# A graph network in one launch: the end reordered with stores row by row, and the second tile of the last weight product made in the front

**Profiler page.** How to read it: one execution, slowest core, us unless ns; L and a number is a source line. 1 busy time by engine, 2 the same in 40 slices (tenths; PEclk the granted TensorE clock), 3 DMA queues, 4 the chain that set the end, 5 groups by cost and what they waited for, 6 DMA issues and landing times.

```text
span 295.2 us, 5764 instructions; the slowest of 8 cores (293.2 to 295.2 us)
## 1 busy us (share of the span) xinstructions
PE 263.1 (89%) x2088; PEld 177.7 (60%) x2088; DVE 224.4 (76%) x584; ACT 177.5 (60%) x382; POOL 140.3 (48%) x194
## 2 busy tenths in 40 slices
PE   0198999999999999999997899988999999997960
PEld 0166777777777778999665455453467544636420
DVE  0589999999999941895897998856984973477864
ACT  1467677667766694961769567755964522433443
POOL 3239678767775797717876962252001130014001
PEclk9999999999999999999999999999999999999996
DMA  7999665455544223006100000000000000000403
GB/s 178 324 276 253 195 214 211 142 162 209 194 152 143 63 90 136 3 0 227 63 1 2 1 2 0 1 2 0 1 2 0 2 0 0 2 0 2 142 1 142
DMA packets 7436, 26.13 MB, mean 89 GB/s; under 512 B 880, under 2 KB 1008, under 8 KB 5360
## 3 DMA queue, kind: packets, MB, share of 16 engines
q1 hardware_dynamic: 7408, 25.76, 26.8%
HBM read 23.66 MB, written 2.10 MB: 87 GB/s over the span
## 4 chain that ended last, share of the span: by engine, by line
PE 67%; DVE 18%; ACT 7%; DMA 3%; issue 3%; POOL 1%; DVEq 0%
PE bank L538 12%; PE bank L530 9%; PE bank L517 8%; PE bank L519 7%; PE bank L518 7%; PE bank L540 7%; PE bank L543 7%; PE bank L541 5%; DMA h_sb<-x_turned 3%; DVE arena L1891 2%; ACT arena L1196 1%; POOL y_f L2177 1%; ACT arena L1223 1%; DVE arena L1883 1%; ACT ws_hi L1069 1%
## 5 line engine op out<-in xcount | busy, mean ns | idle before, releaser
L538 PE MATMUL bank<-arena 128*128 128x512 f16 (+3 forms) x256 | 70.7, 302 | 0.6 <-DVE arena L1436 0.6
L530 PE MATMUL bank<-ident,y_f 128*128 128x128 f32 x256 | 40.1, 283 | 14.5 <-POOL y_f L2177 14.5
L540 PE MATMUL bank<-arena 128*128 128x384 f16 (+1 forms) x192 | 52.7, 274 | 0.0
L543 PE MATMUL bank<-arena 128*128 128x384 f16 (+1 forms) x192 | 52.7, 274 | 0.0
L541 PE MATMUL bank<-arena 128*128 128x128 f16 x256 | 49.6, 220 | 0.0
L1407 DVE TENSOR_REDUCE ss<-t_sb 128x8 f32<-128x1024 f32 x32 | 38.7, 1213 | 11.3 <-ACT t_sb L983 9.8
L1436 DVE TENSOR_TENSOR arena<-bank,arena 128x512 f16<-128x512 f32 x64 | 42.6, 683 | 5.3 <-ACT arena L994 5.3
L994 ACT ACTIVATE arena<-bank 128x512 f16<-128x512 f32 x64 | 38.0, 593 | 10.1 <-PE bank L530 10.0
L530 PEld LDWEIGHTS bank<-ident,y_f 128*128 128x128 f32 x256 | 31.0, 145 | 15.3 <-issue 13.5
L517 PE MATMUL bank<-arena 128*128 128x512 f16 (+1 forms) x100 | 31.2, 328 | 2.7 <-DVE arena L1883 1.6
L541 PEld LDWEIGHTS bank<-arena 128*128 128x128 f16 x256 | 25.2, 98 | 12.9 <-issue 0.7
(11 more groups left out here) (306 smaller groups left out, 652.4 us busy)
## 6 DMA issues: line engine op xcount, KB each, us to landing
h_sb<-x_turned SPq DMA_DIRECT2D x4, 1024.0 KB, 7.7
o_sb<-x_turned SPq DMA_DIRECT2D x3, 1024.0 KB, 6.9
t<-x_turned SPq DMA_DIRECT2D x3, 1024.0 KB, 5.7
wg_both<-x_turned SPq DMA_DIRECT2D x3, 1024.0 KB, 4.8
wl_both<-x_turned SPq DMA_DIRECT2D x3, 1024.0 KB, 4.9
arena<-x_own SPq DMA_DIRECT2D x2, 1024.0 KB, 7.5
o_sb<-L_gnn_W_grav SPq DMA_DIRECT2D x1, 1024.0 KB, 5.3
t<-L_gnn_W_lang SPq DMA_DIRECT2D x1, 1024.0 KB, 6.5
```

What stands on the lines that cost most here:

```text
L530: last = eng.transpose(XT_BANK[n % len(XT_BANK)][:, c], xn_f[:, b, c], ident[:, :])
L538: last = eng.matmul(S_BANK[t][:, r], hi[:, c], hi[:, r], start=first, stop=False)
L540: eng.matmul(S_BANK[t][:, off], hi[:, c], lo[:, off], start=False, stop=False)
L543: last = eng.matmul(S_BANK[t][:, off], lo[:, c], hi[:, off], start=False, stop=False)
```

**Old kernel.**

- time, median of 3 runs: 298.07 us (298.07 to 298.17)
- the profiled execution: 297.17 us in all, its slowest core's span 295.2 us
- spans of the 8 cores: 293.2 to 295.2 us, mean granted clock 0.984 to 0.991
- TensorE busy: 263.1 us, 89% of the span
- VectorE, ScalarE, GpSimd busy: 224.4, 177.5 and 140.3 us
- chain that ended last: PE 67%, DVE 18%, ACT 7%, DMA 3%, issue 3%, POOL 1%

**Reference program.**

```python
# layer 0: a graph of the 512 features, from all 64 rows
mean_sim = einsum('nbl,mbl->nm', x_norm, x_norm) / B          # 512 x 512
A = where(mask of the top 30% of each row, mean_sim, 0)
deg = A.sum(axis=0); dinv = rsqrt(deg)
An = dinv[:, None] * A * dinv[None, :]
out = einsum('sd,sbl->dbl', An, einsum('nbl,lo->nbo', xn, adj)) + bias0
# layers 1 and 2: one token matrix W = adj * adj
out = einsum('bnf,nm->bmf', x, W) + bias
# layer 3, per batch row: two 128 x 128 kernels over the tokens
z_l, z_g, v = h W_lang^T, h W_grav^T, h W_V^T
A_l = relu(zn zn^T) off the diagonal;  A_g = exp(-d2(z_g) / (2 sigma^2)) off the diagonal
K = w * (A_l * adj) / deg_l + (1 - w) * (A_g * adj) / deg_g
out = (K v) W_O^T
# behind each layer
x = (t - mean(t)) / sqrt(var(t) + 1e-5),   t = x + out
```

**Patch.**

- The second tile of M is made between the parts of the graph product, in bank 1 behind tile 0: its first half ahead of the high parts (`spread_high`), its second half between these and the low parts (`spread_low`). ScalarE and VectorE split it there (`first_product_hi(1)`, `first_product_rest(1)`). `WIDE_ORDER` loses one entry, and two tiles of M are left for the last layer.
- The logarithm of a layer norm reads the sum of squares directly, with the scale 1/N and the epsilon as a bias; VectorE's half variance is awaited by `refine` alone. h is kept divided by N, so that the row sums of the last layer are the means themselves; the last layer's `means` are gone, and its squares take `scale=-N` and the sum as bias. Two small tables of constants are set by GpSimd at the start.
- In the last layer, half of the first U product of group 1 goes ahead of the LANG grams, the turns of K trade places with a U product, and the K product of group 1 uses banks 1, 2, 6 and 7 in place of 1, 2, 1, 2. Some splits and squares of ScalarE and VectorE trade places, the third row of the end is squared ahead of the first root, and row 1 is written by ScalarE in place of GpSimd.
- Group 1 is stored in four transfers, one a row.

VectorE's queue at the graph product, before: L1784 are the sums, L1792 the means, L1717 the rests of the transformed rows, L1805 those of the biases.

The diff, without what only follows from it:

```diff
@@ -36,6 +36,9 @@
     K_SCALE = 2.0 ** 8
+
+    EPS_OF = [LN_EPS, LN_EPS * W1_SCALE ** 2, LN_EPS * W1_SCALE ** 4, LN_EPS]
+    RSTD_SCALE = [1.0, 1.0, 1.0 / N, float(N)]
...
@@ -384,8 +389,9 @@
         TWO = [bank[1], bank[2], bank[1], bank[2]]
+        LAST = [bank[1], bank[2], bank[6], bank[7]]
         MIX_BANK = {("A", 0): OWN, ("B", 0): OWN, ("C", 0): OWN, ("A", 1): [bank[0], bank[6], bank[0], bank[6]],
-                    ("B", 1): LATE, ("C", 1): LATE, ("K", 0): TWO, ("K", 1): TWO}
+                    ("B", 1): LATE, ("C", 1): LATE, ("K", 0): TWO, ("K", 1): LAST}
         WIDE_BANK = [bank[0], bank[3], bank[4]]
@@ -415,7 +421,7 @@
         WIDE_ORDER = ([("G", 0, j) for j in range(T)] + [("L", 0, j) for j in range(T)]
-                      + [("M", 0, 1), ("M", 0, 2), ("G", 1, 0), ("M", 0, 3), ("G", 1, 1), ("G", 1, 2), ("G", 1, 3)]
+                      + [("M", 0, 2), ("M", 0, 3)] + [("G", 1, j) for j in range(T)]
                       + [("U", 0, b) for b in ROWS] + [(kind, 1, j) for kind in "LU" for j in range(T)])
@@ -501,13 +507,10 @@
             store(0, slice(0, G))
-            eng.wait_ge(o_dve, 1)
-            eng.wait_ge(o_pool, 3)
-            store(1, slice(0, 2))
-            eng.wait_ge(o_dve, 2)
-            eng.wait_ge(o_act, 3)
-            store(1, slice(2, G))
-            eng.wait_ge(out_sent, 16 * 3)
+            for b, done, count in ((0, o_dve, 1), (1, o_act, 3), (2, o_dve, 2), (3, o_act, 4)):
+                eng.wait_ge(done, count)
+                store(1, slice(b, b + 1))
+            eng.wait_ge(out_sent, 16 * 5)
@@ -617,9 +620,11 @@
                 if k == 2:
-                    if d > 0:
+                    if d > 1:
                         wide_free(wide_at("M", 0, d))
-                    dst = WIDE("M", 0, d) if d > 0 else FIRST_M_BANK
+                    elif d == 1:
+                        eng.wait_ge(prod_used, 2 * T + 1)
+                    dst = WIDE("M", 0, d) if d > 1 else FIRST_M_BANK
                 else:
...
@@ -674,6 +679,9 @@
                         eng.matmul(MIX("A", 0, b)[:, :], xw_lo[:, b, c], an_hi[:, t, :], start=False, stop=False)
+
+            def spread_low(some):
+
                 for b in some:
...
@@ -843,8 +851,12 @@
                 eng.wait_ge(wide_used, wide_at("U", g, b) + 1)
-                if b >= 2:
-                    eng.wait_ge(t_added[g], added_at("K", b - 2) + 1)
+                if b >= 2 and g == 0:
+                    eng.wait_ge(t_added[0], added_at("K", b - 2) + 1)
+                elif b == 2:
+                    eng.wait_ge(sum_ready, NG)
+                elif b == 3:
+                    eng.wait_ge(al_scaled, NG)
                 elif g == 0:
@@ -875,9 +887,10 @@
             xw(1, 1)
-
-
-            spread_first((0, 1))
+            product(2, 1, triangle=False, some=range(2))
+            spread_high((0, 1))
+            product(2, 1, triangle=False, some=range(2, T))
+            spread_low((0, 1))
             spread(0, 2)
@@ -926,25 +939,24 @@
             turn_h(1, 0)
-            product(2, 1, triangle=False)
+            product(2, 2, triangle=False)
             turn_half_distances(0)
...
             turn_h(1, 1)
-            product(2, 2, triangle=False)
+            product(2, 3, triangle=False)
             turn_gram(0)
...
             yt(GRAV, 1, 0)
-            product(2, 3, triangle=False)
+            yt(GRAV, 1, 1)
             spread_norm_column(0)
-            yt(GRAV, 1, 1)
             yt(GRAV, 1, 2)
...
             u_product(0, 0)
+            u_product(0, 1)
             turn_k(0)
-            u_product(0, 1)
+            u_product(0, 2)
             ku(0, 0)
-            u_product(0, 2)
             ku(0, 1)
@@ -955,16 +967,16 @@
             yt(LANG, 1, 3)
+            u_product(1, 0, range(2))
             grams(LANG, 1)
-            u_product(1, 0, range(2))
+            u_product(1, 0, range(2, T))
             turn_gram(1)
-            u_product(1, 0, range(2, T))
             u_product(1, 1, range(2))
...
             u_product(1, 2)
+            turn_k(1)
             u_product(1, 3)
-            turn_k(1)
             for b in ROWS:
@@ -1158,12 +1170,19 @@
                 row = ("ln0", "ln1", "ln2", "ln3", "lang").index(what.split()[0])
-                eng.wait_ge(var_ready[g], r_at(what) + 1)
-                src = half_var[:, g, row, some] if row < 4 else sq_h[:, :]
-                eng.activation(ln_v[:, g, row, some], src, ACT.Ln, scale=-2.0).then_inc(act_link, 1)
+                if row < 4:
+                    eng.wait_ge(dev_done[g], row_at(STAGES[row], some.stop - 1) + 1)
+                    eng.activation(ln_v[:, g, row, some], dev_sum[:, g, row, some], ACT.Ln, scale=1.0 / N,
+                                   bias=norm_eps[:, row:row + 1]).then_inc(act_link, 1)
+                    shift = root_shift[:, row:row + 1]
+                else:
+                    eng.wait_ge(var_ready[g], r_at(what) + 1)
+                    eng.activation(ln_v[:, g, row, some], sq_h[:, :], ACT.Ln, scale=-2.0).then_inc(act_link, 1)
+                    shift = 0.0
                 linked[0] += 1
                 eng.wait_ge(act_link, linked[0])
-                eng.activation(r0[:, g, row, some], ln_v[:, g, row, some], ACT.Exp, scale=-0.5).then_inc(r0_ready[g], 1)
+                eng.activation(r0[:, g, row, some], ln_v[:, g, row, some], ACT.Exp, bias=shift,
+                               scale=-0.5).then_inc(r0_ready[g], 1)
@@ -1183,17 +1202,20 @@
-                n = STAGES.index(stage)
-                if stage in "AK":
-                    eng.wait_ge(mean_done[g], added_at(stage, b) + 1)
-                    src, centre = t_sb[g][:, b, :], neg_mean[:, g, n, b:b + 1]
+                n, scale = STAGES.index(stage), 1.0
+                if stage == "A":
+                    eng.wait_ge(mean_done[g], b + 1)
+                    src, centre = t_sb[g][:, b, :], neg_mean[:, g, b:b + 1]
+                elif stage == "K":
+                    eng.wait_ge(t_added[g], added_at("K", b) + 1)
+                    src, centre, scale = t_sb[g][:, b, :], t_sum[:, g, 3, b:b + 1], -float(N)
                 else:
...
                         centre = shifted[:, g, b:b + 1]
-                eng.activation(x_in[g][:, b, :], src, ACT.Square, bias=centre,
+                eng.activation(x_in[g][:, b, :], src, ACT.Square, bias=centre, scale=scale,
                                accum_out=dev_sum[:, g, n, b:b + 1]).then_inc(dev_done[g], 1)
...
@@ -1231,9 +1253,9 @@
-            def first_product_hi():
-                eng.wait_ge(prod_done, 2 * T + 1)
-                eng.activation(m_hi[:, 0, :], FIRST_M_BANK[:, :], ACT.Copy, scale=M_SCALE).then_inc(mhi_done, 1)
+            def first_product_hi(d):
+                eng.wait_ge(prod_done, 2 * T + 1 + d)
+                eng.activation(m_hi[:, d, :], FIRST_M_BANK[:, :], ACT.Copy, scale=M_SCALE).then_inc(mhi_done, 1)
...
@@ -1305,6 +1327,8 @@
+            eng.wait_ge(const_set, 6)
+            first_product_hi(1)
             for b in range(G - 1):
@@ -1351,23 +1375,22 @@
             ht_split(1, 0)
-            product_hi(1)
+            product_hi(2)
             gravity(0)
...
             copy_gram(LANG, 0)
-            product_hi(2)
+            product_hi(3)
             root_of("lang", 0)
...
             yt_split(GRAV, 1, 0)
-            product_hi(3)
             yt_split(GRAV, 1, 1)
...
             u_split(0, 0)
+            u_split(0, 1)
             turned_split(kt_hi[:, :], "K", 0, K_SCALE)
-            u_split(0, 1)
             u_split(0, 2)
...
@@ -1387,14 +1410,15 @@
             u_split(1, 2)
+            turned_split(kt_hi[:, :], "K", 1, K_SCALE)
             u_split(1, 3)
-            turned_split(kt_hi[:, :], "K", 1, K_SCALE)
             deviations("K", 1, 0)
             deviations("K", 1, 1)
+            deviations("K", 1, 2)
             root_of("ln3", 1, HALVES[0])
-            deviations("K", 1, 2)
             deviations("K", 1, 3)
             root_of("ln3 end", 1, HALVES[1])
+            output(1, (1,))
             output(1, (3,), "ln3 end")
@@ -1758,9 +1782,12 @@
-            eng.wait_ge(mhi_done, 1)
-            eng.scalar_tensor_tensor(out=m_lo[:, 0, :], in0=FIRST_M_BANK[:, :], scalar=M_SCALE, in1=m_hi[:, 0, :],
-                                     op0=ALU.mult, op1=ALU.subtract).then_inc(prod_used, 1)
+            def first_product_rest(d):
+                eng.wait_ge(mhi_done, d + 1)
+                eng.scalar_tensor_tensor(out=m_lo[:, d, :], in0=FIRST_M_BANK[:, :], scalar=M_SCALE, in1=m_hi[:, d, :],
+                                         op0=ALU.mult, op1=ALU.subtract).then_inc(prod_used, 1)
+
+            first_product_rest(0)
             eng.wait_ge(db_done, 1)
...
@@ -1834,14 +1862,19 @@
                 eng.wait_ge(dev_done[g], row_at(STAGES[layer], some.stop - 1) + 1)
-                eps = LN_EPS * (1.0, W1_SCALE ** 2, W1_SCALE ** 4, 1.0)[layer]
```

(39 more changed lines are left out.)

54 lines of the change are left out of this document (29 added, 25 removed).

**Estimate beforehand.** TensorE, busy 89% at full clock, was taken to bound the kernel, with a TensorE-free chain behind its last matmul. +2.0 - 0.8 - 1.94 - 2.6 = -3.34 us from the 298.07 median gave 294.7, range 293.3 to 296.8.

**Outcome.** The kernel now needs 1.5% less time.

The changed kernel takes 293.38 us (median of 4 runs, 293.11 to 293.51) against 298.07: a ratio of 0.9846, 95% interval 0.9829 to 0.9863, so 4.7 us faster. The forecast was 294.7 us, 3.3 us faster. The measured time lies inside the stated range of 293.3 to 296.8 us by 0.08 us only, and outside 293.6 to 295.5 us, the range that the prediction gave to its own sum. Executions in which the cores of a whole die ran at a lower clock and the time grew by tens of us are left out of every number here.

What follows compares the result with a forecast made beforehand.

Steps and rivals of the forecast that it cites:

- A: Rival: roots and Laplacian give nothing because VectorE is behind with other work; 295.9 us; chance 0.14.
- B: Rival: the final stores queue on each other, row 3's still needs 2.7 us; 295.7 us; chance 0.10.
- the front's bounds: Limits for the product moved to the graph product: 1.3 us if the later queue has slack, 2.0 us taken.
- the stores: End of group 1: the last store carries 256 KB, not 512, and lands after 2.1 to 2.2 us; -0.5 us.
- the roots: Layer norms: the logarithm no longer waits for VectorE's half variance; -0.8 us, bounds 0 and -1.1.
- the Laplacian: Group 1's LANG grams: half a U product fills the 1.94 us idle; diagonal product 0.37 us earlier (0 to 0.55).
- The product at the front: Graph product: the second tile of the last weights' product moved there delays TensorE and VectorE's queue; +2.0 us.
- The late product: Before the GRAV rest at 237.13: one product fewer wins 1.94 us of its 2.59; bounds 0 and -2.59.
- The end: Group 1's end: U3 covers K's turn, no means, ScalarE sets the pace; -2.2 us, bounds -1.6 and -2.6.
- the matmul of 179.35: Sign of being right, behind the graph product: this matmul would start near 181.4 us.
- rival D: The new idle of about 1.6 us at 274 halves TensorE's clock for 42 matmuls, +9.1 us; 303.8 us; chance 0.08.
- C: Rival: VectorE covers the late place, so neither its 1.94 us nor the roots' 0.8 is won; 297.4 us; chance 0.06.

Runs made afterwards that it cites:

- e1: Changed kernel with the second tile of the last weight product put back late, behind the first half distances of group 0, in its old bank: 292.33 us.
- e6: Kernel before with only the second tile of the last weight product moved to around the spread of the first degrees: 298.36 us, against 297.59 at the same time.
- e3: Changed kernel with the first half U product of group 1 behind the grams again, and two splits and sums in their old order: 293.97 us.
- e2: Changed kernel with group 1 stored in two stores of two rows each again, instead of four of one row: 294.47 us.
- e11: Changed kernel with group 1's last U product ahead of the turning of K again, its split and rest ahead of K's: 294.36 us.
- e4: Changed kernel with the layer norms' logarithm waiting for VectorE's half variance again, though still reading the raw sum of squares: 294.76 us.
- e7: Changed kernel with one bias row's rest moved behind the weights' split and four gate operations behind the rows of h on VectorE: 292.60 us.
- e8: Changed kernel with the whole second U product of group 1 ahead of the spread of the norms, the last split around turning K: 292.41 us.
- e12: Kernel before with TensorE's idles of 0.92 and 1.94 us filled by a small input product and half a U product done later before: 296.21 us.

**Why the prediction was right, and where it was not.**

The time fell inside the range by 0.08 us, and that is luck: what the range was drawn for, rivals A and B and the front's bounds, is not what took the time down to its edge. The path's gain on an undisturbed core, 3.3, is the sum's 3.34, in part because errors cancelled. The other 1.4 us came from a mechanism that the prediction had weighed, and looked for in the changed kernel and not in the one before.

By the parts, each against its run: the product +0.6 net (e1, e6), the half product and grams -0.3 (e3), the stores -0.7 (e2), the order of the end -1.2 (e11), the roots -1.8 (e4): -3.4 in sum, where the tails give -3.3. The fit is luck. Of e4's 1.8 only about 0.65 is a difference between the kernels before and after, and of e2's 0.7 only about 0.3. With these the sum is -1.9, and some 1.4 has no run of its own. By the traces it stands in the step of the Laplacian beyond e3 (0.5) and behind the first sum of the end (0.9), where the means are gone; no run puts the means back.

- **The product at the front, +2.0: mis-sized, it was +2.57.** The 1.52 of TensorE were right (the first half ends at the graph product without idle, 164.37). VectorE's part was put at 0.6 for the rest alone, and 2.0 was then taken where the working gave 2.1. The step took the durations of before for instructions that now met GpSimd's at another moment: the two bias rows' rests took 1.38 and 0.69, not 0.76 and 0.81, 0.50 more in sum. With TensorE's 1.51 and the tile's 0.61 that is 2.6, which is how late the fourth sum is, and TensorE waited 0.72 there, over the 0.5 that the prediction named as a sign against itself. The page SBUF — State Buffer of the Trainium skill (Who interferes with whom) says that a VectorE instruction with two SBUF inputs and a GpSimd instruction that reads SBUF exclude each other; the rows agree, with VectorE 0.62 longer now and GpSimd's pair 0.34 longer before. The prediction used that rule at 269 and not at this place.
- **The roots, -0.8: it was -0.65.** The two places gave what was forecast: the refinement of the third norm follows its variance by 0.26 instead of 0.67, which is 0.41, and the place in group 1 gave 0.46 (0.4 and 0.39 forecast). The missed part is a price that the step put at nothing, the bias operand, 0.10 for each operation. It shows at the second norm of group 0, whose refinement stood 0.81 behind the variance and now stands 0.99 behind it:

```profile
183.12 0.16 DVE L1838 TENSOR_SCALAR half_var<-dev_sum 128x4 f32<-128x4 f32 x1
...
183.93 0.16 DVE L1829 TENSOR_TENSOR r_t<-r 128x4 f32<-128x4 f32 x1
```

```profile
185.13 0.16 DVE L1866 TENSOR_SCALAR half_var<-dev_sum 128x4 f32<-128x4 f32 x1
...
186.12 0.16 DVE L1857 TENSOR_TENSOR r_t<-r 128x4 f32<-128x4 f32 x1
```

- **The late product, -1.94: exact.** From the turn of h of group 1 to 258.85 the balance went from +1.92 to -0.02. The wait at the GRAV rest grew from 0.29 to 0.65 (0.8 to 0.9 forecast).
- **The Laplacian, -0.37: it was -0.83 to the spread of the norms,** of which e3 gives 0.3 to the order. By the traces the diagonal product started 0.55 earlier (269.62 with the 0.58 against 270.75), the bound that the prediction did not take, although the refinement ahead of it took 0.88 beside GpSimd (at 268.19), and it took 0.69 instead of 0.98. That the rest beyond e3's 0.3 comes from the means that VectorE no longer makes is argued; no run here takes it apart.
- **The end, -2.2, and the stores, -0.4 to -0.5:** from the spread of the norms (-0.85) to the last output (-2.92) it was 2.07, where the forecast had 1.8 (2.18 without the 0.37). Up to the first sum the forecast holds, 1.16 won against 1.18. Behind it ScalarE was faster than forecast: the first three squares took 2.13 in all, not 3 x 0.81, as 0.81 was the pace of before, with the means between. The stores gave 0.34.
- **Errors cancelled.** At 258.85 the balance was -0.02 where -0.74 was forecast; the steps behind it won back 0.65. Two of the prediction's signs show it: the matmul of 179.35 came at 181.92 on that clock, not near 181.4, and the K product started 2.59 before 283.84, not 2.8. The sum, 3.34 against 3.3, is better than its terms.
- **The 1.3 us that the sum did not have: the clock.** The step that failed is the argument against rival D: "after the 1.94 idle at 267 the clock stayed at its full level". That was read on the page, which is of the slowest core of one execution, core 3. In that same execution cores 0, 4 and 6 had fallen to 1.2 GHz behind that idle and core 7 behind the one of 0.92. The prediction also set the 0.9 between the profiled execution and the median aside as an offset. It was a sign of this: in 49 of the 50 executions of the kernel before that were timed beside the experiments the slowest core was one of the low ones, and the profiled execution, which is not among the 50, is of the other kind. So rival D's mechanism was real, but it stood in the kernel before, and the change took it out by filling both idles. The new idles of 0.72, 0.65 and 1.29 brought no fall in the profiled execution of the changed kernel, and the runs e2, e3, e4, e7, e8 and e11, which all have some of them, show none in 232 records. e12 shows the clock's gain in the kernel before, with nothing of the change in it but the half U product. The price of a fall was far off too: rival D put half clock on 42 matmuls, 9.1 us, and a fall here cost 1.2 to 1.9.

Rivals A, B and C fell: e4 and e3 show the roots and the Laplacian to count, e2 the stores, and the balance at 258.85 the late place.

**What to carry to other kernels.**

Before a wait of TensorE is costed, look at the clock of every core, not at the page's one: the slowest core of one execution may be a full-clock core that started late, while the median is set by cores that fell. A median that stands over the profiled time by more than the runs' spread is worth a look at the same table. When an instruction of VectorE or its neighbours move, look up how it will lie against GpSimd's instructions: the same bias row's rest took 0.76 in one order of arrival, at GpSimd's cost of 0.34, and 1.38 in the other. And filling an idle of TensorE with work that was wanted later anyway can pay although the path is not shorter by it (e12), while moving work into an idle smaller than the work costs the difference (e1, e6).

**What the runs showed of the hardware.**

- TensorE's granted clock fell to 1.2 GHz behind idles of 0.92 (with one of 1.02 shortly ahead of it) and 1.94 us, on some cores and in some executions and not in others of the same program: 286 of 400 core records of before were low, 42 of 96 with the late idle alone, 9 of 72 with the front one alone, none of 48 with neither. An idle of 1.42 at the late place (e3), one of 1.29 (changed kernel, e4, e11) and two of 1.58 in one execution (e12) brought none in these runs. So the length of the idle alone does not decide it, as a shorter one, 0.92, did bring falls. What decides it on a single core stays open: cores with the same idle to 0.01 us differ. The page TensorE: Matmul & The Clock Gate of the Trainium skill (HAM oscillation) says that an idle TensorE goes back to half clock; the windows above agree, with 0.63 to 0.85 of full. A fall here cost 1.2 to 1.9 us.
- A store of 256 KB landed in 2.2 us, one of 512 KB in 2.7 and 2.9.
- A VectorE `tensor_tensor` with two inputs from SBUF, on 64 partitions and 512 columns, took 0.69 while GpSimd idled, 0.76 and 0.81 where it met the end of one of GpSimd's subtractions, and 1.38 where it met one that had 0.8 left to run. GpSimd's pair took 2.38 where it came first and 2.72 where VectorE's instruction got in between.
